# First attention: TensorE's order of two first-pass units, two score products, the sums of two groups back, two score products

## The chip, the cores and the metric

The kernel runs on one core of one Trainium2 chip. The metric is the device time of one execution in microseconds (us); three runs of the kernel before gave 2953.74, 2964.94 and 2966.27, median 2964.94. Engines: PE is TensorE, DVE is VectorE, ACT is ScalarE, POOL is GpSimd, SP is SyncE, which only issues transfers here. PEld is PE's loading of the stationary operand, which may run beside matmuls.

## The reference

Eight residual blocks follow each other on x of 4 x 1024 x 128. The change lies in the first one, a softmax attention with 16 heads of 8 channels per batch (64 heads in all), whose scores get a bias that depends on the distance between query and key:

```
scores = jnp.einsum('bhqd,bhkd->bhqk', q, k) * scale
attn = jax.nn.softmax(scores + bias, axis=-1)
out = jnp.einsum('bhqk,bhkd->bhqd', attn, v)
x = x + (out @ w_out + b_out)
```

The other blocks (two mixtures of experts, a retention, a second softmax attention over kept keys, two linear layers, an RWKV block) are untouched. The second attention matters for the reading: it is built like the first.

## The kernel before

The function `attention` (it starts at line 435) treats two heads at once, 32 pairs. Queries and keys are split into bf16 parts that stand on the partitions, so the bias is part of the products. A pair goes through two passes.

The **first pass** finds each query's largest score, which the second pass subtracts. It has 16 units (8 tiles of 128 queries, two heads). A unit, `first_pass(p, m)`, is two matmuls side by side on different rows of the array (lines 561 and 563) into one of two buffers of psA; DVE takes the negative maximum over 1024 keys (`maxima`, line 631) and frees the buffer by the semaphore a_taken. After the 16th, DVE writes the maxima as two bf16 columns (lines 637, 639), PE turns them (`turn_max`, line 570) through the same two buffers of psA, DVE copies the turned rows out (`shift_row`, line 647), and two transfers from SP put them among the query rows.

The **second pass** has 32 products per pair, `second_pass(p, c)` (line 580), keys on the partitions and 512 queries along the row, each into one of three buffers of psS. ACT takes the exponential (`exps`, line 674) into a ring of 16 slots e, which frees the psS buffer by e_ready. Four products (two heads, two halves of the queries) form group t of 128 keys, 8 groups per pair. `weighted(p, t)` (line 593) multiplies the four exponentials of a group with the values and a column of ones, in four products that sum over the groups in psO. After group 7, ACT copies psO out (`take_sums`, line 680) and SP stores it.

What sets the order: each engine runs its own program in the order in which the code issues it; semaphores tie them. PE's program is the loop that the change rewrites. Beside the second pass of pair p it runs the first pass of pair p+2. At the end of each pair PE waits until its own last score product is complete (s_ready) and adds one to pair_free, on which SP waits before it loads the inputs of a later pair into the same slot (lines 489 to 493, behind the store of the sums, line 518, in SP's order). The first unit of a pair also waits for these loads (loaded) and for the constant rows (features_rest); `weighted(p, 0)` also waits for the values (vh_ready, from POOL) and for ACT's copy of the pair before (ot_ready).

For the last two pairs no first pass is left, and PE runs the second pass alone. The second attention (`kept_attention`) has the same parts under the names ca_..., and there the wait for s_ready at a pair's end is followed by a first-pass unit (line 2210):

```
pe.wait_ge(s_ready, STEPS * (p + 1))
pe.sem_inc(pair_free, 1)
if p + 2 < PAIRS:
    first_pass(p + 2, 7)
```

Of the kernel before, what the change touches and what calls it, by code (L numbers as in the profile page):

```python
# [8 lines left out]
TILES = T // P  # L9
# [425 lines left out]
def attention(nc, env, st, QS, KS, KF, VTOK, sums, out_bias):  # L435
# [8 lines left out]
    PAIRS = HEADS // 2  # L444
    SLOTS = 4
    RING = 16
    CHUNKS = 4 * TILES
    UNITS = 2 * TILES
    SHIFT_AT = 96
    FULL_ROWS = SHIFT_AT + SHIFT_ROWS  # L450
    PART = 3 * HD
# [24 lines left out]

    order = [(m, 0) for m in range(UNITS)] + [("turn", 0)] + [(m, 1) for m in range(UNITS)]
    for p in range(PAIRS):
        order += [(m, p + 2) for m in range(2)] + [("turn", p + 1)] + [(m, p + 2) for m in range(2, UNITS)]
    uses = {x: n for n, x in enumerate(x for x in order if x[1] < PAIRS)}  # L480

    with nc.Block() as block:
        @block.sync
        def _(sp):
# [22 lines left out]
            for p in range(PAIRS):  # L507
                sp.wait_ge(a_taken, uses["turn", p] + 1)
                for r in range(SHIFT_ROWS):
                    sp.dma_start(qt[SHIFT_AT + r:SHIFT_AT + r + 1, p % SLOTS].rearrange("o r (a t) -> o (r a) t", a=TILES),  # L510
                                 mrow[r * 2 * TILES:(r + 1) * 2 * TILES, p % 2, :]).then_inc(shifted[p % 2], 16)
# [31 lines left out]
        @block.tensor  # L543
        def _(pe):
            def keep_warm(n):
                for _ in range(n):
                    pe.matmul(psO[:], env.identb[:], warm[:], start=True, stop=True)

            def psA_free(use):
                if use >= 2:  # L550
                    pe.wait_ge(a_taken, use - 1)

            def first_pass(p, m):
                u, use = p % SLOTS, uses[m, p]
                r, j = m // TILES, m % TILES
                if m == 0:
                    pe.wait_ge(loaded[u], LOADS * (p // SLOTS + 1))
                    pe.wait_ge(features_first if p == 0 else features_rest, 48)
                psA_free(use)
                tile = slice(j * P, (j + 1) * P)  # L560
                pe.matmul(psA[:, use % 2, 0:512], qt[0:2 * PART, u, r, tile], kt[0:2 * PART, u, r, 0:512],  # L561
                          start=True, stop=True)
                pe.matmul(psA[:, use % 2, 512:T], qb[64:64 + 2 * PART, u, r, tile], kb[64:64 + 2 * PART, u, r, 512:T],  # L563
                          start=True, stop=True).then_inc(a_ready, 1)

            def turn_max(p):
                use = uses["turn", p]
                pe.wait_ge(m2_ready, p + 1)
                psA_free(use)
                pe.transpose(psA[0:4 * TILES, use % 2, 0:P // 2].bitcast(BF16), m2[:, p % 2, :],  # L570
                             env.identb[:]).then_inc(a_ready, 1)

            def second_pass(p, c):
                u, n = p % SLOTS, CHUNKS * p + c
                if c == 0:
                    pe.wait_ge(shifted[p % 2], 16 * SHIFT_ROWS * (p // 2 + 1))
                if n >= 3:
                    pe.wait_ge(e_ready, n - 2)
                t, r, q = c // 4, c // 2 % 2, c % 2
                pe.matmul(psS[:, n % 3, :], kt[0:FULL_ROWS, u, r, t * P:(t + 1) * P],  # L580
                          qt[0:FULL_ROWS, u, r, q * 512:(q + 1) * 512], start=True, stop=True).then_inc(s_ready, 1)

            def weighted(p, t):
                n = CHUNKS * p + 4 * t
                pe.wait_ge(e_ready, n + 4)
                if t == 0:
                    pe.wait_ge(vh_ready, p + 1)
                    if p >= 1:
                        pe.wait_ge(ot_ready, p)
                for r in range(2):  # L590
                    for q in range(2):
                        at = 32 * (2 * r + q)
                        ins = pe.matmul(psO[at:at + 32, :], vh[:, p % 2, TILES * r + t, :], e[:, (n + 2 * r + q) % RING, :],  # L593
                                        start=(t == 0), stop=(t == TILES - 1))
                ins.then_inc(av_done, 1)

            pe.wait_ge(warm_ready, 1)
            pe.wait_ge(ones_ready, 1)
            keep_warm(30)
            for m in range(UNITS):  # L600
                first_pass(0, m)
                keep_warm(2)
            turn_max(0)
            for m in range(UNITS):
                first_pass(1, m)
                keep_warm(2)
            for p in range(PAIRS):
                for c in range(CHUNKS):
                    second_pass(p, c)
                    if c == 3 and p >= 1:  # L610
                        weighted(p - 1, TILES - 1)
                    if c == 4 and p + 1 < PAIRS:
                        turn_max(p + 1)
                    if c % 4 == 1 and p + 2 < PAIRS:
                        first_pass(p + 2, c // 2)
                        first_pass(p + 2, c // 2 + 1)
                    if c >= 7 and c % 4 == 3:
                        weighted(p, (c - 7) // 4)
                pe.wait_ge(s_ready, CHUNKS * (p + 1))
                pe.sem_inc(pair_free, 1)  # L620
            weighted(PAIRS - 1, TILES - 1)

        @block.vector
        def _(dve):
            dve.memset(warm[:], 1.0).then_inc(warm_ready, 1)
            dve.memset(kt[SHIFT_AT:P], 1.0).then_inc(ones_ready, 1)

            def maxima(p, m):
                use = uses[m, p]
                dve.wait_ge(a_ready, use + 1)  # L630
                dve.tensor_reduce(partial[:, p % 2, m:m + 1], psA[:, use % 2, :], AX.X, ALU.max,  # L631
                                  negate=True).then_inc(a_taken, 1)

            def shift_parts(p):
                dve.wait_ge(a_taken, uses[UNITS - 1, p] + 1)
                high = m2[:, p % 2, 0:2 * TILES]
                dve.tensor_copy(high, partial[:, p % 2, :]).then_inc(own_d, 1)
                dve.wait_ge(own_d, p + 1)
                dve.tensor_tensor(m2[:, p % 2, 2 * TILES:4 * TILES], partial[:, p % 2, :], high,
                                  ALU.subtract).then_inc(m2_ready, 1)  # L640
# [7 lines left out]

            for m in range(UNITS):
                maxima(0, m)  # L650
# [16 lines left out]
        @block.scalar  # L667
        def _(act):
            def exps(p, c):
                n = CHUNKS * p + c  # L670
                act.wait_ge(s_ready, n + 1)
                if c % 4 == 0 and n >= RING:
                    act.wait_ge(av_done, (n - RING) // 4 + 1)
                act.activation(e[:, n % RING, :], psS[:, n % 3, :], ACT.Exp).then_inc(e_ready, 1)  # L674

            def take_sums(p):
                act.wait_ge(av_done, TILES * (p + 1))
                if p >= 2:
                    act.wait_ge(stored[p % 2], 16 * (p // 2))
                act.activation(ot[:, p % 2, :], psO[:], ACT.Copy).then_inc(ot_ready, 1)  # L680

            for p in range(PAIRS):
                for c in range(CHUNKS):
                    exps(p, c)
                    if c == 4 and p >= 1:
                        take_sums(p - 1)
            take_sums(PAIRS - 1)

# [1313 lines left out]
def kept_attention(nc, env, i, st, QS, KV, LASTD, sums):  # L2002
# [20 lines left out]
    WIDTH = 2 * SECOND_AT  # L2023
    SHIFT_AT = 96
    FULL_ROWS = SHIFT_AT + SHIFT_ROWS
    q_rows = SPLITS * HD
# [52 lines left out]
    with nc.Block() as block:  # L2079
        @block.sync  # L2080
        def _(sp):
# [26 lines left out]
            for p in range(PAIRS):  # L2108
                sp.wait_ge(a_taken, uses["turn", p] + 1)
                for r in range(SHIFT_ROWS):  # L2110
                    sp.dma_start(qt[SHIFT_AT + r:SHIFT_AT + r + 1, p % SLOTS].rearrange("o r (a t) -> o (r a) t", a=TILES),
                                 mrow[r * 2 * TILES:(r + 1) * 2 * TILES, p % 2, :]).then_inc(shifted[p % 2], 16)
# [533 lines left out]
def softmax_block_a(nc, env, i):  # L2646
# [3 lines left out]
    with Stage(nc, "aw") as sw:  # L2650
# [28 lines left out]
        with Stage(nc, "aa") as st:  # L2679
            attention(nc, env, st, QS, KS, KF, VTOK, sums, bo[:])  # L2680
# [34 lines left out]
```

## Time and profile before

| | us |
|---|---|
| median of three runs | 2964.94 |
| the profiled execution's own time | 2962.11 |
| its span, first to last instruction | 2960.3 |
| PE busy in the span (13752 matmuls) | 1976.9 |
| DVE busy | 1748.0 |
| ACT busy | 1249.0 |
| the maxima, line 631 (512) | 601.9 |
| the exponentials, line 674 (1024) | 553.7 |
| score products, line 580 (1024) | 316.0 |
| weighted sums, line 593 (2048 records) | 273.7 |
| first pass, lines 561 and 563 (512 each) | 160.6 each |

The mean granted clock of PE over the span is 0.828 of full speed; it has two levels, 1.2 and 2.4 GHz. The first attention's second pass runs from 238 to 918 us of the span. In a timeline row stand the start, the length from the first start to the last end, the engine, the line, the operation with its output and inputs, and how many instructions were merged into the row (x2); a bracket gives the engine's idle time before it and what ended it. Matmuls overlap: the length of one is its latency, and what it takes from PE is the distance from its start to the next start. A line-593 row has eight records because each product of f32 operands is recorded twice.

### The profile page before, as it was taken

What the parts mean: (1) busy time and instruction counts of PE and PEld (TensorE: products, weight loads), DVE (VectorE), ACT (ScalarE), POOL (GpSimd) and SP (SyncE); (2) the same over time, 40 slices, a digit from 0 to 9 for tenths busy, and PEclk for the clock granted to TensorE, in tenths of its full rate; (3) what the DMA queues carried; (4) which work ended last, traced back from release to release, by engine and by line L of the source; (5) the groups of instructions that cost most, each with busy time, mean ns of one, the idle gap of its engine ahead of it and who ended that gap; (6) DMA issues with size and microseconds to landing.
All of it is one profiled execution on the core that took longest, in us unless ns stands there. A gap on an engine that the chain in (4) does not pass through costs nothing. (4 is left out here: it accounts for less than half of the span.)

```text
span 2960.3 us, 39365 instructions
## 1 busy us (share of the span) xinstructions
PE 1976.9 (67%) x13752; PEld 943.6 (32%) x13752; DVE 1748.0 (59%) x3276; ACT 1249.0 (42%) x2471; POOL 879.7 (30%) x1122
## 2 busy tenths in 40 slices
PE   0349999999996207775874037746069999647913
PEld 0212222222223206664543026633012222335613
DVE  2658999999982571112753731125868788454853
ACT  0206888888883103233551013313006666314721
POOL 0100000000000116672741037751245554022942
PEclk9779999999998558897885569977569999868956
DMA  4241121222211302230002012224102222000001
GB/s 130 85 137 44 48 72 48 67 52 63 56 39 53 100 13 41 41 45 13 2 2 57 1 18 44 46 36 156 40 11 59 68 67 69 31 1 1 2 0 29
DMA packets 136172, 139.78 MB, mean 47 GB/s; under 512 B 25296, under 2 KB 90961, under 8 KB 135985
## 3 DMA queue, kind: packets, MB, share of 16 engines
q1 hardware_dynamic: 107248, 118.04, 14.2%
q0 software_dynamic: 28736, 19.30, 4.8%
q8 instruction: 111, 1.82, 0.2%
q14 instruction: 77, 0.62, 0.1%
HBM read 69.01 MB, written 67.73 MB: 46 GB/s over the span
## 5 line engine op out<-in xcount | busy, mean ns | idle before, releaser
L631 DVE TENSOR_REDUCE aa_partial<-aa_psA 128x1 f32<-128x1024 f32 x512 | 601.9, 1219 | 70.0 <-PE aa_psA L563 70.0
L674 ACT ACTIVATE aa_e<-aa_psS 128x512 f32<-128x512 f32 x1024 | 553.7, 597 | 184.2 <-PE aa_psS L580 182.9
L580 PE MATMUL aa_psS<-aa_qt,aa_kt 98*128 98x512 bf16 x1024 | 316.0, 386 | 3.9 <-ACT aa_e L674 3.9
L593 PE MATMUL aa_psO<-aa_e,aa_vh 128*32 128x512 f32 x2048 | 273.7, 606 | 0.5 <-ACT aa_ot L680 0.4
L2347 DVE TENSOR_REDUCE ca_partial<-ca_psA 128x2 f32<-128x784 f32 x256 | 240.8, 971 | 43.5 <-PE ca_psA L2212 38.2
L2404 ACT ACTIVATE ca_e<-ca_psS 128x512 f32<-128x512 f32 x384 | 204.8, 600 | 81.1 <-PE ca_psS L2229 80.9
L2152 POOL DMA_INDIRECT ca_g<-c_records,ca_idxT x192 | 182.1, 949 | 147.9 <-DVE ca_idxT L2342 76.8
L536 POOL COPY aa_vh<-aw_vtok 128x144 f32<-128x144 f32 x32 | 10.1, 317 | 677.8 <-PE aa_psO L593 677.7
L561 PE MATMUL aa_psA<-aa_kt,aa_qt 48*128 48x512 bf16 x512 | 160.6, 387 | 5.5 <-DVE aa_partial L631 5.5
L563 PE MATMUL aa_psA<-aa_kb,aa_qb 48*128 48x512 bf16 x512 | 160.6, 387 | 0.0
L580 PEld LDWEIGHTS aa_psS<-aa_qt,aa_kt 98*128 98x128 bf16 x1024 | 62.1, 97 | 287.1 <-ACT aa_e L674 254.8
L1426 DVE TENSOR_TENSOR f1e_yg<-f1e_psY,fw_b 128x256 f32<-128x256 f32 x32 | 13.6, 424 | 191.9 <-PE f1e_psY L1318 174.9
L1426 DVE TENSOR_TENSOR f2e_yg<-f2e_psY,fw_b 128x256 f32<-128x256 f32 x32 | 13.6, 425 | 190.0 <-PE f2e_psY L1318 173.4
L1285 POOL DMA_INDIRECT f_total<-f1e_yg,f_idxT x64 | 102.4, 1600 | 60.8 <-DVE f1e_yg L1430 44.5
L1285 POOL DMA_INDIRECT f_total<-f2e_yg,f_idxT x64 | 102.4, 1600 | 55.3 <-DVE f2e_yg L1430 36.4
L2229 PE MATMUL ca_psS<-ca_qt,ca_kt 98*128 98x512 bf16 x384 | 116.3, 385 | 1.2 <-ACT ca_e L2404 0.6
L1378 ACT ACTIVATE f2e_xg<-f2e_psG 128x256 f32<-128x256 f32 x32 | 12.3, 383 | 231.3 <-PE f2e_psG L1298 231.3
L1271 POOL DMA_INDIRECT f2e_g<-f_normed,f_idxT x64 | 63.8, 996 | 137.2 <-POOLq L84 118.0
L2252 PE MATMUL ca_psO<-ca_e,ca_vh 128*32 128x512 f32 x768 | 102.3, 605 | 0.6 <-ACT ca_e L2404 0.5
L1378 ACT ACTIVATE f1e_xg<-f1e_psG 128x256 f32<-128x256 f32 x32 | 12.3, 383 | 209.5 <-PE f1e_psG L1298 209.5
L561 PEld LDWEIGHTS aa_psA<-aa_kt,aa_qt 48*128 48x128 bf16 x512 | 47.3, 93 | 146.9 <-issue 93.8
L1271 POOL DMA_INDIRECT f1e_g<-f_normed,f_idxT x64 | 65.6, 1025 | 91.5 <-issue 90.9
(500 smaller groups left out, 3978.9 us busy)
## 6 DMA issues: line engine op xcount, KB each, us to landing
aa_qt<-a_q_parts SPq DMA_DIRECT2D x32, 384.0 KB
a_sums<-aa_ot SPq DMA_DIRECT2D x32, 256.0 KB, 2.1
c_sums<-ca_ot SPq DMA_DIRECT2D x32, 256.0 KB, 2.0
c_records<-cq_rec SPq DMA_DIRECT2D x4, 1600.0 KB, 6.7
a_q_parts<-ar_part SPq DMA_DIRECT2D x24, 256.0 KB
a_q_parts<-aq_part SPq DMA_DIRECT2D x24, 256.0 KB, 3.2
a_k_parts<-aq_part SPq DMA_DIRECT2D x24, 256.0 KB, 3.5
aa_kt<-a_k_parts SPq DMA_DIRECT2D x64, 96.0 KB
```

The source lines that it names most:

```text
L561: pe.matmul(psA[:, use % 2, 0:512], qt[0:2 * PART, u, r, tile], kt[0:2 * PART, u, r, 0:512], start=True, stop=True)
L563: pe.matmul(psA[:, use % 2, 512:T], qb[64:64 + 2 * PART, u, r, tile], kb[64:64 + 2 * PART, u, r, 512:T], start=True, stop=True).then_inc(a ...
L580: pe.matmul(psS[:, n % 3, :], kt[0:FULL_ROWS, u, r, t * P:(t + 1) * P], qt[0:FULL_ROWS, u, r, q * 512:(q + 1) * 512], start=True, stop=Tru ...
L593: ins = pe.matmul(psO[at:at + 32, :], vh[:, p % 2, TILES * r + t, :], e[:, (n + 2 * r + q) % RING, :], start=(t == 0), stop=(t == TILES - 1))
L631: dve.tensor_reduce(partial[:, p % 2, m:m + 1], psA[:, use % 2, :], AX.X, ALU.max, negate=True).then_inc(a_taken, 1)
L674: act.activation(e[:, n % RING, :], psS[:, n % 3, :], ACT.Exp).then_inc(e_ready, 1)
L1271: pool.indirect_dma_start(g[:, n % AHEAD, f * D:(f + 1) * D], None, normed, bass.IndirectOffsetOnAxis(ap=idxT[:, e, f * B + b:f * B + b + ...
L1285: pool.indirect_dma_start(total, bass.IndirectOffsetOnAxis(ap=idxT[:, e, f * B + b:f * B + b + 1], axis=0), yg[:, n % 3, f * D:(f + 1) * D ...
L2152: pool.indirect_dma_start(g[:, u, r, f, :], None, KV, bass.IndirectOffsetOnAxis(ap=idxT[:, f, h:h + 1], axis=0)).then_inc(gathered[u], 16)
L2229: pe.matmul(psS[:, n % 3, :], kt[0:FULL_ROWS, u, key_columns(r, t)], qt[0:FULL_ROWS, u, r, q * 512:(q + 1) * 512], start=True, stop=True). ...
L2347: dve.tensor_reduce(partial[:, p % 2, 2 * m:2 * m + 2], psA[:, use % 2, :].rearrange("p (j k) -> p j k", j=2)[:, :, 0:COLS], AX.X, ALU.max ...
L2404: act.activation(e[:, c, :], psS[:, n % 3, :], ACT.Exp).then_inc(e_ready, 1)
```

## The change

Only `attention` changes. On PE, a round of the loop over groups issues two units of the first pass of pair p+2, two score products of group t, the weighted sums of two groups back (LAG = 2; for the first two groups those of the pair before), at group 0 the turn, and two more score products of group t. Before, the units came between the first two and the last two score products of a group, and the sums of one group back after all four. On ACT, the copy of the sums moves from behind the fifth exponential of the next pair to behind the seventh. No instruction is added or removed.

```diff
+    LAG = 2
...
             for p in range(PAIRS):
-                for c in range(CHUNKS):
-                    second_pass(p, c)
-                    if c == 3 and p >= 1:
-                        weighted(p - 1, TILES - 1)
-                    if c == 4 and p + 1 < PAIRS:
+                for t in range(TILES):
+                    if p + 2 < PAIRS:
+                        first_pass(p + 2, 2 * t)
+                        first_pass(p + 2, 2 * t + 1)
+                    second_pass(p, 4 * t)
+                    second_pass(p, 4 * t + 1)
+                    if t >= LAG:
+                        weighted(p, t - LAG)
+                    elif p >= 1:
+                        weighted(p - 1, TILES + t - LAG)
+                    if t == 0 and p + 1 < PAIRS:
                         turn_max(p + 1)
-                    if c % 4 == 1 and p + 2 < PAIRS:
-                        first_pass(p + 2, c // 2)
-                        first_pass(p + 2, c // 2 + 1)
-                    if c >= 7 and c % 4 == 3:
-                        weighted(p, (c - 7) // 4)
+                    second_pass(p, 4 * t + 2)
+                    second_pass(p, 4 * t + 3)
                 pe.wait_ge(s_ready, CHUNKS * (p + 1))
                 pe.sem_inc(pair_free, 1)
-            weighted(PAIRS - 1, TILES - 1)
+            for t in range(TILES - LAG, TILES):
+                weighted(PAIRS - 1, t)
...
-                    if c == 4 and p >= 1:
+                    if c == 6 and p >= 1:
                         take_sums(p - 1)
```

PE's program around the border between two pairs, before; the semaphores that a row waits for stand in brackets. The fourth row is the first instruction of the new pair, and the turn (line 570) comes in its second group:

```order
L580 MATMUL aa_psS<-aa_qt,aa_kt 128x512 [waits aa_e_ready] x2
L593 MATMUL aa_psO<-aa_e,aa_vh 32x512 [waits aa_e_ready]
L593 MATMUL aa_psO<-aa_e,aa_vh 32x512 x3
L580 MATMUL aa_psS<-aa_qt,aa_kt 128x512 [waits aa_s_ready,aa_e_ready,aa_shifted0]
L580 MATMUL aa_psS<-aa_qt,aa_kt 128x512 [waits aa_e_ready]
L561 MATMUL aa_psA<-aa_kt,aa_qt 128x512 [waits aa_a_taken,aa_features_rest,aa_loaded2]
L563 MATMUL aa_psA<-aa_kb,aa_qb 128x512
L561 MATMUL aa_psA<-aa_kt,aa_qt 128x512 [waits aa_a_taken]
L563 MATMUL aa_psA<-aa_kb,aa_qb 128x512
L580 MATMUL aa_psS<-aa_qt,aa_kt 128x512 [waits aa_e_ready] x2
L593 MATMUL aa_psO<-aa_e,aa_vh 32x512 [waits aa_e_ready]
L593 MATMUL aa_psO<-aa_e,aa_vh 32x512 x3
```

The same border in the changed kernel, whose lines are numbered one higher here (562 for 561, 581 for 580, 594 for 593, 571 for 570):

```order
L594 MATMUL aa_psO<-aa_e,aa_vh 32x512 x3
L581 MATMUL aa_psS<-aa_qt,aa_kt 128x512 [waits aa_e_ready] x2
L562 MATMUL aa_psA<-aa_kt,aa_qt 128x512 [waits aa_s_ready,aa_a_taken,aa_features_rest,aa_loaded2]
L564 MATMUL aa_psA<-aa_kb,aa_qb 128x512
L562 MATMUL aa_psA<-aa_kt,aa_qt 128x512 [waits aa_a_taken]
L564 MATMUL aa_psA<-aa_kb,aa_qb 128x512
L581 MATMUL aa_psS<-aa_qt,aa_kt 128x512 [waits aa_e_ready,aa_shifted0]
L581 MATMUL aa_psS<-aa_qt,aa_kt 128x512 [waits aa_e_ready]
L594 MATMUL aa_psO<-aa_e,aa_vh 32x512 [waits aa_e_ready]
L594 MATMUL aa_psO<-aa_e,aa_vh 32x512 x3
L571 MATMUL aa_psA<-main_identb,aa_m 32x128 [waits aa_a_taken,aa_m2_ready]
L581 MATMUL aa_psS<-aa_qt,aa_kt 128x512 [waits aa_e_ready] x2
```

The wait for s_ready now stands before a first-pass unit, right behind the score products that it waits for; before, a block of weighted sums stood between them. The turn has moved from between two score products to behind the weighted sums.

ACT's program from the first pair on, before, and then of the changed kernel (679 for 674, 685 for 680); x37 is the first pair's 32 exponentials and the next pair's first five:

```order
L674 ACTIVATE aa_e<-aa_psS 128x512 x37
L680 ACTIVATE aa_ot<-aa_psO 128x512
L674 ACTIVATE aa_e<-aa_psS 128x512 x32
L680 ACTIVATE aa_ot<-aa_psO 128x512
L674 ACTIVATE aa_e<-aa_psS 128x512 x32
```

After:

```order
L679 ACTIVATE aa_e<-aa_psS 128x512 x39
L685 ACTIVATE aa_ot<-aa_psO 128x512
L679 ACTIVATE aa_e<-aa_psS 128x512 x32
L685 ACTIVATE aa_ot<-aa_psO 128x512
L679 ACTIVATE aa_e<-aa_psS 128x512 x32
```

Each copy of the sums stands two exponentials later. DVE's, POOL's and SP's programs keep their order.

## Rows read from the trace of the kernel before

**Rows 1.** Windows: stretch, its length, busy (count) of PE PEld DVE ACT POOL, clock, DMA, GB/s.

```profile
400.00:500.00 100.00, 100.00 (x609) 22.65 (x605) 90.42 (x91) 83.20 (x156) 3.90 (x6) 1.00 0.21 53
```

**Rows 2.** Page, costliest groups (busy, mean ns, idle before, releaser); waits table (us, times, longest).

```profile
L631 DVE TENSOR_REDUCE aa_partial<-aa_psA 128x1 f32<-128x1024 f32 x512 | 601.9, 1219 | 70.0 <-PE aa_psA L563 70.0
...
PEld aa_psO L593 <- ACT aa_e L674: 89.6, 210, 1.0
```

**Rows 3.** Timeline of one group inside a pair, all engines.

```profile
509.55 2.16 ACT L674 ACTIVATE aa_e<-aa_psS 128x512 f32<-128x512 f32 x4 [0.45 <-PE aa_psS L580]
...
509.66 0.39 PE L561 MATMUL aa_psA<-aa_kt,aa_qt 48*128 48x512 bf16 x1
...
509.88 0.38 PE L561 MATMUL aa_psA<-aa_kt,aa_qt 48*128 48x512 bf16 x1
...
510.09 2.36 DVE L631 TENSOR_REDUCE aa_partial<-aa_psA 128x1 f32<-128x1024 f32 x2 [0.27 <-PE aa_psA L563]
...
510.19 0.61 PE L580 MATMUL aa_psS<-aa_qt,aa_kt 98*128 98x512 bf16 x2
...
510.73 1.06 PE L593 MATMUL aa_psO<-aa_e,aa_vh 128*32 128x512 f32 x8
...
511.73 0.60 PE L580 MATMUL aa_psS<-aa_qt,aa_kt 98*128 98x512 bf16 x2
...
512.27 0.39 PE L561 MATMUL aa_psA<-aa_kt,aa_qt 48*128 48x512 bf16 x1
```

**Rows 4.** Second attention: timeline at a pair's end; who waited for psS; a window.

```profile
2296.77 0.39 PE L2239 MATMUL ca_psS<-ca_qt,ca_kt 98*8 98x512 bf16 x2
...
2297.32 0.32 PE L2210 MATMUL ca_psA<-ca_kt,ca_qt 24*128 24x392 bf16 x1 [0.16 <-PE ca_psS L2239]
...
PE ca_psA L2210: 4.8, 30
...
2300.00:2350.00 50.00, 49.27 (x407) 13.17 (x406) 39.98 (x55) 35.38 (x67) 27.45 (x38) 1.00 0.29 77
```

**Rows 5.** Timeline from one pair's border to the next, the turn and the copy.

```profile
516.97 0.61 PE L580 MATMUL aa_psS<-aa_qt,aa_kt 98*128 98x512 bf16 x2
...
517.51 0.39 PE L561 MATMUL aa_psA<-aa_kt,aa_qt 48*128 48x512 bf16 x1
...
518.60 1.07 PE L593 MATMUL aa_psO<-aa_e,aa_vh 128*32 128x512 f32 x8
...
519.60 0.39 PE L580 MATMUL aa_psS<-aa_qt,aa_kt 98*128 98x512 bf16 x1
...
519.92 0.23 PE L570 MATMUL aa_psA<-main_identb,aa_m 128*32 128x128 bf16 x1
...
520.08 0.39 PE L580 MATMUL aa_psS<-aa_qt,aa_kt 98*128 98x512 bf16 x1
...
520.42 0.09 PEld L561 LDWEIGHTS aa_psA<-aa_kt,aa_qt 48*128 48x128 bf16 x1 [0.25 <-DVE aa_partial L631]
...
520.52 0.59 ACT L680 ACTIVATE aa_ot<-aa_psO 128x512 f32<-128x512 f32 x1
...
538.75 0.39 PE L561 MATMUL aa_psA<-aa_kt,aa_qt 48*128 48x512 bf16 x1
```

**Rows 6.** Timeline of the last two pairs: the sums waiting for the copy.

```profile
881.44 0.59 ACT L680 ACTIVATE aa_ot<-aa_psO 128x512 f32<-128x512 f32 x1
...
882.18 1.07 PE L593 MATMUL aa_psO<-aa_e,aa_vh 128*32 128x512 f32 x8 [0.19 <-ACT aa_ot L680]
```

**Rows 7.** Traffic of the transfers, 40 slices of 480 to 560 us.

```profile
GB/s 265 180 41 0 0 0 0 0 8 0 174 297 110 0 0 0 0 0 8 0 5 325 193 55 0 0 0 0 0 8 0 134 261 151 32 0 0 0 0 0
```

**Rows 8.** The first pair: timeline rows of PE and DVE, and a window.

```profile
244.29 1.94 PE L593 MATMUL aa_psO<-aa_e,aa_vh 128*32 128x512 f32 x8
...
247.26 2.36 DVE L631 TENSOR_REDUCE aa_partial<-aa_psA 128x1 f32<-128x1024 f32 x2 [1.79 <-PE aa_psA L563]
...
244.00:246.00 2.00, 2.00 (x9) 0.20 (x8) 1.47 (x2) 1.06 (x2) 0.00 (x0) 0.50 0.02 3
```

## The prediction, made before the changed kernel ran

> F stands for one unit of the first pass (lines 561 and 563), S for one second-pass product (line 580), W for the weighted sums of one group (line 593, four products), T for the turn (line 570); S(4t) is the first product of group t, W(t) the sums that read group t's exponentials.
>
> **What bounds the kernel now.** The change touches the first attention alone, 238 to 918 us of the span, so I read first the busy times by stretch [rows 1]: from 300 to 870 us every 100 us look alike, with PE called 100 of 100 us busy, DVE 90.4 and ACT 83 to 84, at a granted clock of 1.00. Then the groups by line [rows 2]: DVE idles before its maxima and every such gap is ended by PE; of PE the waits table says that W's weight loads stood 89.6 us behind ACT's exponentials. That last row must not be believed before the order of time is read. There [rows 3] one group is F F S S W S S, and F comes again 2.61 us later (509.66, 512.27; from 509.66 to 517.51 [rows 5] three groups, 2.617 each). PE's gaps from start to start are: F to F 0.22, F to S 0.31, S and S together 0.54, W 1.00, S and S 0.54, sum 2.61. So PE is full and its own length is the period; DVE's pair of maxima takes 2.36 and starts 0.43 after the first F, ACT's four exponentials take 2.16 and then wait 0.45 for the next S. DVE is close behind, though: its second maximum ends 0.43 + 2.36 = 2.79 after F, and the second F of the next group, which needs that buffer, starts 0.05 later, which is where 2.617 instead of 2.61 comes from. As for W: the exponentials that the W of 513.35 (one period after 510.73) reads are the four that end at 509.55 + 2.16 = 511.71, 1.6 us earlier. W waits for nobody; the row of 89.6 us names the last event, not a delay.
>
> **The change part by part.** *The order inside a group.* Before, a round is S S F F S S W; after, F F S S W S S. Read as a ring, with F F first, both are F F S S W S S. What differs is the number of the group: the F F now come two S earlier against the second pass, and W reads exponentials that are older still. Neighbours on PE are the same, so all seven gaps stay, the sum stays 2.61, and DVE's and ACT's chains keep their distance. W's older input removes no wait, since there was none. Worth: 0 for some 240 groups.
>
> *The end of a pair.* Here the ring is cut. PE waits until its last S of the pair is complete and then frees the pair. Before, W(6) stands between that S and the wait, and S after W, at 516.97, is not late: from the F of 512.27 to that of 517.51 are 5.24, two ordinary groups [rows 3, 5]. So it was free. After, the last S is followed at once by the wait and by F of the next pair, with everything behind it in PE's queue. The first attention shows no such wait, but the later attention does [rows 4]: its last S products start at 2296.77, are complete at 2297.16, and the F behind the same pair of statements starts at 2297.32, 0.16 of PE idle, 30 times in 4.8 us. So F starts 0.39 + 0.16 = 0.55 after the last S instead of 0.27: 0.28 lost per pair. Bounds: a plain wait on one semaphore costs 0.05 (DVE to F, above), which makes it 0.17; F at a pair's head has two more satisfied waits in front of it (loads, features) than the row of the later attention, and if each costs what the two extra instructions there cost, (0.16 - 0.05)/2 = 0.055, it is 0.39. I take 0.28, the row that shows the very statements. The Trainium skill ("Advanced Engine Details and Errata", section Network/Comms) gives 50 to 100 ns for a sequencer's reading of a semaphore; an estimate by that page, four reads after the 0.39, would make the loss 0.32 to 0.52, and the time 2973 to 2979. No run here shows the price of one read.
>
> *The turn.* Before [rows 5], T sits between two S: 519.60, 519.92, 520.08, and the next F, at 520.42, waits for DVE; from F to F this round is 517.51 to 520.42 = 2.91. After, T follows W: on PE 0.22 + 0.31 + 0.54 + 1.05 (W's 1.00, and 0.05 more as S to T is 0.32 where S to S is 0.27) + 0.16 + 0.54 = 2.82, on DVE 0.43 + 2.36 + 0.05 = 2.84; the later decides. Gain 0.07; between 0 and 0.10.
>
> *The copy of the sums.* It moves from behind the fifth exponential to behind the seventh, as W(7) of the previous pair now follows two S later; W(0) still follows one group behind and needs that copy. From W(7), 518.60, to the copy's end is 520.52 + 0.59 = 521.11, so 2.51. Where the trace shows W(0) waiting for it, W starts 0.15 after the copy's end (881.44 + 0.59 = 882.03, then 882.18) [rows 6]: 2.66 after W(7), against 2.62 in PE's own round, which no longer contains T. Loss 0.04; between 0 and 0.15 (the W of rows 6 stood 0.19).
>
> *Transfers.* The copy ends 2.84 + 1.07 (F F S S before W(7)) + 2.51 = 6.4 us after the pair's first F, where it was 521.11 - 517.51 = 3.6; SP's store, the loads for the pair three ahead and the row of maxima queue behind it in one order. Their traffic starts behind the copy, in the slice from 520 us on, and is over by 528, within 7 us of the copy's end at 521.11 [rows 7]; F of that pair comes at 538.75, 17.6 us after the copy, after the change 21.5 - 6.4 = 15. Still covered by 8 us. POOL's copy of the values, once per pair, has a whole pair's time too.
>
> *Start and end.* At the start no W stands in the second group of pair 0; before, one did, at a granted clock of 0.50 (1.2 GHz), took 1.94, and DVE then idled 1.79 for F [rows 8]. I count -1.5, between -1.8 and +1. At the end two more S and a W are left once F is exhausted: 0.54 + 1.00 = +1.5, between 0 and 2. Together 0.
>
> *Sum.* 0.28 - 0.07 + 0.04 = 0.25 per pair. It applies to the 29 borders behind which an F follows: 29 x 0.25 = +7.2 us. The profiled execution took 2962.1 (span 2960.3), so 2969.3 on its terms; the median of the three runs is 2.8 above it, hence **2972**. The low ends give 0.17 - 0.10 + 0 = 0.07, +2 us; the high ends 0.39 - 0 + 0.15 = 0.54, and 2 more for the ends, +18 us. All low or all high ends at once are unlikely.
>
> **The rivals.** *A, DVE covers the gap: no change, 2965.* For it: DVE is busy 90.4 of 100 us [rows 1], the closest to full but for PE, and behind a pair's last maximum it has the two small operations on the maxima to do, so that it isn't ready for the new F at once; what of the 0.28 falls into that costs nothing, and if DVE set the pace all of it would. Against it: DVE is held up by PE in every group [rows 2, 3], and in the rest of the pair nothing gives the time back. 16%. The Trainium skill ("Perfetto Trace Analysis", section Identifying the Most-Contended Engine) would decide for this rival: there the busiest engine binds, and PE is judged by its weight loads instead of its matmuls, which makes DVE the bound. The trace disagrees in the releasers of DVE's gaps.
> *B, W did wait: faster.* If the 89.6 us [rows 2] were real, two groups of distance would remove all of them: 2965 - 90 = 2875. Against it the 1.6 us worked out above. This is also the case in which the change does what its name suggests; by the ring it changes nothing there. 4%.
> *C, the restart is dear: slower.* If behind the wait the whole queue of PE starts late, the waits of F being taken one after another, then from 0.51 per pair on (14.8 / 29) it is slower by over 0.5%; that needs F 0.81 after the last S or later, three times the ordinary 0.27. At 0.9 it is 0.63 - 0.03 = 0.60 per pair, +17, 2982. The later attention's 0.55 speaks against it, the two further waits for it. 8%.
> *D, the clock falls at the pair border: slower.* The trace has one such stretch, 244 to 246 us [rows 8], and DVE lost 1.79 us by it; at each of 29 borders that is +52, 3017. In the later attention, with 0.16 of idle PE at each border, the granted clock stays 1.00 [rows 4]. 2%.
>
> **How the numbers follow.** My forecast has 70%, A 16, B 4, C 8, D 2. What a measurement here can tell from no change is about 0.5%, 14.8 us. My forecast and A lie within it, but for the forecast's high end beyond 2979.7, 2 in 100: faster 4%, same 84%, slower 12%. The range holds A and the forecast: from 2959 (A's 2965 less half of the 12.5 us over which the three runs spread) to 2982 (C).
>
> **What would show it.** In the trace after, right inside the group: F every 2.62 us, W with no wait. Right at the border: F about 0.55 after the last S with PE idle some 0.16 before it, released by PE's own S, about 29 times, and the pair's period 21.49 where it is 21.24 now (517.51 to 538.75) [rows 5]. F behind T 2.84 after the first F. W(0) starting 0.15 after the copy's end. A border gap of 0.27 would confirm A, one over 0.81 C; a group period other than 2.62 would overthrow the ring argument, and with it the forecast.

## The result and the profile after

Twenty runs of the changed kernel gave a median of 2978.24 us (2969.52 to 2994.07), twenty of the kernel before beside them 2964.60. The ratio is 1.0046, interval 1.0028 to 1.0064: about 13.6 us slower, between 8 and 19. The prediction was 2972, range 2959 to 2982, with a loss of 7 us, less than 0.5%, as the most likely case. The sign holds, the loss stays under 0.5%, and the time lies in the range, which would have held no change as well; the effect is about twice the one that was worked out. The profiled execution of after took 2984.99, its span is 2983.2 (before 2962.11 and 2960.3), clock 0.824 (0.828).

Two profiled spans differ by more than the change, so the first attention is measured by itself: from its first F to the start of the last copy of the sums. Before, 200.41 to 918.27, 717.9 us; after, 202.53 to 931.95, 729.4, which is 11.6 more. From that copy to the end of the span after takes 2051.3 us, before 2042.0. But this stretch, which the change does not touch, takes 2040 to 2058 us in the traces of the experiments below, with either order on PE, so its 9 us are scatter and not the change.

Page of after: busy times; the groups of the maxima and of the exponentials; then one row of the waits table for 300 to 870 us and a window (stretch, length, busy of PE PEld DVE ACT POOL, clock, DMA, GB/s).

```profile
PE 1987.1 (67%) x13752; PEld 946.5 (32%) x13752; DVE 1750.3 (59%) x3276; ACT 1249.5 (42%) x2471; POOL 879.7 (29%) x1122
...
L636 DVE TENSOR_REDUCE aa_partial<-aa_psA 128x1 f32<-128x1024 f32 x512 | 602.1, 1219 | 77.7 <-PE aa_psA L564 77.7
L679 ACT ACTIVATE aa_e<-aa_psS 128x512 f32<-128x512 f32 x1024 | 553.7, 597 | 195.8 <-PE aa_psS L581 192.1
...
PEld aa_psO L594 <- ACT aa_e L679: 77.7, 183, 0.4
...
400.00:500.00 100.00, 98.25 (x604) 21.77 (x600) 89.61 (x87) 82.31 (x154) 3.91 (x6) 1.00 0.27 64
```

The work is the same: as many matmuls, maxima of the same length. What grew is idle time on the followers, DVE's from 70.0 to 77.7 [rows 2], and PE, which was called busy for 100.00 us of 100 [rows 1], is called busy for 98.25, at the same clock of 1.00. The label of 89.6 us in front of W [rows 2], which two groups of distance should have emptied if it had been a wait, still stands there with 77.7 in the stretch 300 to 870 (79.7 there before).

Timeline of PE around two borders between pairs, after (start, length, engine, line, operation; the bracket is idle time and its end):

```profile
501.99 0.60 PE L581 MATMUL aa_psS<-aa_qt,aa_kt 98*128 98x512 bf16 x2
502.93 0.37 PE L562 MATMUL aa_psA<-aa_kt,aa_qt 48*128 48x512 bf16 x1 [0.33 <-DVE aa_partial L636]
...
503.47 0.60 PE L581 MATMUL aa_psS<-aa_qt,aa_kt 98*128 98x512 bf16 x2
504.00 1.07 PE L594 MATMUL aa_psO<-aa_e,aa_vh 128*32 128x512 f32 x8
504.88 0.22 PE L571 MATMUL aa_psA<-main_identb,aa_m 128*32 128x128 bf16 x1
505.04 0.61 PE L581 MATMUL aa_psS<-aa_qt,aa_kt 98*128 98x512 bf16 x2
505.77 0.39 PE L562 MATMUL aa_psA<-aa_kt,aa_qt 48*128 48x512 bf16 x1
...
508.38 0.39 PE L562 MATMUL aa_psA<-aa_kt,aa_qt 48*128 48x512 bf16 x1
...
508.94 0.60 PE L581 MATMUL aa_psS<-aa_qt,aa_kt 98*128 98x512 bf16 x2
509.50 1.07 PE L594 MATMUL aa_psO<-aa_e,aa_vh 128*32 128x512 f32 x8
...
511.03 0.39 PE L562 MATMUL aa_psA<-aa_kt,aa_qt 48*128 48x512 bf16 x1
...
523.58 0.61 PE L581 MATMUL aa_psS<-aa_qt,aa_kt 98*128 98x512 bf16 x2
524.49 0.37 PE L562 MATMUL aa_psA<-aa_kt,aa_qt 48*128 48x512 bf16 x1 [0.30 <-DVE aa_partial L636]
```

A row x2 gives the start of its first S. The second one shows alone in a window that opens after the first has ended; here it is for the S in front of the F of 517.51 before [rows 5], and then for the two borders of after:

```profile
517.20 0.38 PE L580 MATMUL aa_psS<-aa_qt,aa_kt 98*128 98x512 bf16 x1
...
502.21 0.38 PE L581 MATMUL aa_psS<-aa_qt,aa_kt 98*128 98x512 bf16 x1
...
523.81 0.38 PE L581 MATMUL aa_psS<-aa_qt,aa_kt 98*128 98x512 bf16 x1
```

So the second S starts 0.23 after the first, and the ordinary distance from it to F is 0.31 (517.20 to 517.51). At the two borders F stands 0.71 and 0.68 behind the last S, a gap of 0.37 to 0.40 beyond the ordinary; over 26 borders the mean is 0.38. (The prediction and the expectations below halve the 0.54 that two S take: they put the last S 0.04 later and count 0.27 where 0.31 is ordinary, and 0.64 to 0.67 for this border. The gap beyond the ordinary is the same.) The bracket names DVE's maxima as its end, but those were over; the wait in front of this F is for PE's own S, so the label is again that of the last event known. The two borders are 21.56 apart; before, 517.51 to 538.75 was 21.24 [rows 5]. Behind the border an ordinary group follows (505.77 to 508.38), and one with W(0), which starts 0.56 instead of 0.54 behind S.

DVE at the same border:

```profile
502.95 0.17 DVE L644 TENSOR_TENSOR aa_m<-aa_partial,aa_m 128x16 bf16<-128x16 f32 x1
503.36 2.36 DVE L636 TENSOR_REDUCE aa_partial<-aa_psA 128x1 f32<-128x1024 f32 x2 [0.24 <-PE aa_psA L564]
```

DVE's last small operation ends at 503.12, and it idles 0.24 for the late F: it covers a part of the gap only.

The 11.6 us by place: 29 borders with a period of 21.568 instead of 21.245 (means of 25 and 26 pairs), 0.32 each, are 9.4. From the last F to the last copy 43.58 instead of 41.99 (876.28 to 918.27 before, 888.37 to 931.95 after) are 1.6. From the second F of the second-pass stretch to the ninth, 12.55 instead of 12.07 (240.00 to 252.07 before, 242.24 to 254.79 after), are 0.5.

### The profile page after: what moved, and what is told of

It reads as the page before. It is cut to its first block and busy times, and to the rows that moved or that the text cites. A ratio compares the mean times of both kernels' runs of the same rounds, so it can differ in the third digit from the quotient of the medians.

```text
span 2983.2 us, 39365 instructions
## 1 busy us (share of the span) xinstructions
PE 1987.1 (67%) x13752; PEld 946.5 (32%) x13752; DVE 1750.3 (59%) x3276; ACT 1249.5 (42%) x2471; POOL 879.7 (29%) x1122
## 5 line engine op out<-in xcount | busy, mean ns | idle before, releaser
L636 DVE TENSOR_REDUCE aa_partial<-aa_psA 128x1 f32<-128x1024 f32 x512 | 602.1, 1219 | 77.7 <-PE aa_psA L564 77.7
L1431 DVE TENSOR_TENSOR f2e_yg<-f2e_psY,fw_b 128x256 f32<-128x256 f32 x32 | 13.6, 424 | 197.4 <-PE f2e_psY L1323 180.4
L1431 DVE TENSOR_TENSOR f1e_yg<-f1e_psY,fw_b 128x256 f32<-128x256 f32 x32 | 13.6, 424 | 190.0 <-PE f1e_psY L1323 181.9
```

## The experiments

The theory is that the border between pairs costs, because PE waits for its own last S with F right behind, and that nothing else in the new order does. The rivals: the place of the sums or of the turn does something too; DVE sets the pace and covers the gap (A); W did wait (B).

**The changed kernel once more**, as a yardstick beside the next three.

> The changed kernel once more, beside the others on one chip. Border theory (PE stands still behind its last score product of a pair, because the wait for s_ready now has nothing in front of it to hide it): from the last score product to the first unit of the next pair 0.64 to 0.67, pair period 21.56, time about 11.5 above the kernel before (29 borders x 0.32 = 9.3, some 2 at the two ends). Rival (the 0.4% came from stages outside the attention and is scatter): period as before, 21.24, or time within 5 of the kernel before.

It gave 1.0044 (1.0027 to 1.0061), period 21.564, the attention 729.1 us long. The effect is steady.

**Only the wait, put back behind sums.** The changed order stays; the wait for s_ready and the release of the pair move behind the first W of the next pair:

```diff
+                    if t == 0 and p >= 1:
+                        pe.wait_ge(s_ready, CHUNKS * p)
+                        pe.sem_inc(pair_free, 1)
...
-                pe.wait_ge(s_ready, CHUNKS * (p + 1))
-                pe.sem_inc(pair_free, 1)
```

> The changed order, but the wait for s_ready and the increment of pair_free moved behind the next weighted sums, those of group 6, in group 0 of the next pair. Border theory: the first unit starts 0.27 after the last score product as in every group, period 21.24 or a little less, PE idle at the border gone, time 9 below the changed kernel and 2 above the kernel before. Rival order (what costs is that the first-pass units come two score products earlier, or the turn behind the sums): period stays 21.5, time stays 11 to 14 above.

Ratio 1.0007 (0.9989 to 1.0025), period 21.27, the attention 720.5 us, 2.6 above before. PE at a border there:

```profile
518.95 0.60 PE L581 MATMUL aa_psS<-aa_qt,aa_kt 98*128 98x512 bf16 x2
519.48 0.39 PE L562 MATMUL aa_psA<-aa_kt,aa_qt 48*128 48x512 bf16 x1
...
521.46 0.22 PE L571 MATMUL aa_psA<-main_identb,aa_m 128*32 128x128 bf16 x1
...
522.40 0.39 PE L562 MATMUL aa_psA<-aa_kt,aa_qt 48*128 48x512 bf16 x1 [0.18 <-DVE aa_partial L637]
```

The last S starts at 519.17 and F stands 0.31 behind it, the ordinary distance, with no idle time, and the border's 9.4 us are gone but for 29 x 0.025 = 0.7. The rest of the new order is worth what start and end cost. But F to F over the turn is 2.92 here, as before (2.91), not the 2.84 of after: the gain on the turn went with the gap.

**Only the wait, in the old order.** The kernel before, with wait and release in front of the pair's last W instead of behind it:

```diff
+                    if c == CHUNKS - 1:
+                        pe.wait_ge(s_ready, CHUNKS * (p + 1))
+                        pe.sem_inc(pair_free, 1)
                     if c >= 7 and c % 4 == 3:
                         weighted(p, (c - 7) // 4)
-                pe.wait_ge(s_ready, CHUNKS * (p + 1))
-                pe.sem_inc(pair_free, 1)
```

> The kernel before, with one thing changed: the wait for s_ready and the increment of pair_free stand in front of the last weighted sums of a pair instead of behind them. Border theory: these sums start 0.55 to 0.65 after the last score product instead of 0.27, period 21.24 + 0.28 to 0.38, time 9 to 12 above the kernel before over 31 borders, although the order of all matmuls is the old one. Rival order: no change, since the order is untouched.

It gave 1.0047 (1.0028 to 1.0067), and once more, with runs of its own beside it:

> The kernel before with the wait for s_ready in front of the last sums of a pair, once more: its first trace has an attention 5.5 longer than before (period 21.42), its timed runs were 14 longer (8 to 20). Border theory: 5 to 6, so a ratio of 1.002; if the runs stay at 1.004 or over, something outside the attention's trace takes the rest.

1.0035 (1.0018 to 1.0053). Both traces agree with each other: period 21.42, the attention 723.5 us in both, 5.6 more than before. PE at a border:

```profile
519.08 0.60 PE L580 MATMUL aa_psS<-aa_qt,aa_kt 98*128 98x512 bf16 x2
519.83 1.06 PE L593 MATMUL aa_psO<-aa_e,aa_vh 128*32 128x512 f32 x8
```

The last S starts at 519.30, W 0.53 behind it instead of 0.31: 0.22 for the wait. So one moved statement makes a gap in the old order too. It is smaller than the 0.28 to 0.38 expected and than that of after, where more waits stand in line behind the one for S (next experiment but one). By their ratios these runs lie 14 and 10 us above the kernel before; the trace explains 5.6. The low ends are 8 and 5 us: the first interval leaves the 5.6 out, the second just holds it. The stretch behind the attention, 2043.5 and 2050.4 us in the two traces, scatters as in the others, and what the rest is stays open.

**Only the distance of the sums.** The kernel before with W two groups back and the copy behind the ninth exponential; the wait stays behind a W:

```diff
-                    if c == 3 and p >= 1:
-                        weighted(p - 1, TILES - 1)
+                    if c in (3, 7) and p >= 1:
+                        weighted(p - 1, TILES - 2 + c // 4)
...
-                    if c >= 7 and c % 4 == 3:
-                        weighted(p, (c - 7) // 4)
+                    if c >= 11 and c % 4 == 3:
+                        weighted(p, (c - 11) // 4)
```

> The kernel before, with one thing changed: the weighted sums are those of two groups back (and ACT's copy of the sums stands four exponentials later). Ring argument: the sums waited for nothing, so group 2.62, pair period 21.24, time within 3 of the kernel before (one more block of sums, about 1, at the end). Rival B (the 89.6 us that the waits table puts to the sums behind the exponentials were real): up to 90 faster.

1.0009 (0.9987 to 1.0030), period 21.267, the attention 719.5 us, 1.7 more: 0.6 over the borders (0.02 each), 0.6 behind the last F, where one more W is left, and 0.5 at the start, where a second group has no sums, as in after. Exponentials that are a group older win nothing. Rival B is false, and the 89.6 us in the waits table were a label.

**The two waits for the loads, out of the border.** The changed kernel with the waits for loads and constant rows moved in front of the last two S of the pair before, where PE doesn't stand still:

```diff
-                if m == 0:
+                if m == 0 and p < 3:
                     pe.wait_ge(loaded[u], LOADS * (p // SLOTS + 1))
...
+                    if t == TILES - 1 and p + 3 < PAIRS:
+                        pe.wait_ge(loaded[(p + 3) % SLOTS], LOADS * ((p + 3) // SLOTS + 1))
+                        pe.wait_ge(features_rest, 48)
                     second_pass(p, 4 * t + 2)
```

> The changed kernel with the two waits of a pair's first unit for loads and constant rows moved in front of the last two score products of the pair before, so that only s_ready, the increment and a_taken stand between the last score product and the unit, as in the second attention. Theory that each satisfied wait behind the blocking one costs about 0.05: the unit starts 0.54 after the last score product instead of 0.65, period 21.45 instead of 21.56, 3 below the changed kernel. Rival (the restart has one price, whatever stands behind it): 0.65 and 21.56 stay.

```profile
519.38 0.60 PE L581 MATMUL aa_psS<-aa_qt,aa_kt 98*128 98x512 bf16 x2
520.13 0.37 PE L562 MATMUL aa_psA<-aa_kt,aa_qt 48*128 48x512 bf16 x1
```

Last S at 519.60, F 0.53 behind it, the same 0.22 beyond the ordinary as with one wait in the old order. The period falls to 21.406, by 0.16, the attention to 724.5 us, 4.9 less than after. So the two waits, satisfied long ago, cost 0.16 at the border, 0.08 each and not the 0.05 expected, and nothing in their new place. The ratio, 1.0005 (0.9984 to 1.0027), is +1.5 us with 8 at its high end; the trace's +6.7 lies within it.

**Four satisfied waits more at the border.** The changed kernel with waits for four semaphores that were set long before, in front of F:

```diff
                 pe.sem_inc(pair_free, 1)
+                if p + 3 < PAIRS:
+                    pe.wait_ge(features_first, 48)
+                    pe.wait_ge(warm_ready, 1)
+                    pe.wait_ge(ones_ready, 1)
+                    pe.wait_ge(vh_ready, 1)
```

> The changed kernel with four more waits, all long satisfied, between the increment of pair_free and a pair's first unit. Theory of 0.05 per wait: the unit starts 0.86 after the last score product, period 21.77, time 6 above the changed kernel. Rival (one price for the restart): 0.65, 21.56, no change against it.

```profile
502.06 0.60 PE L581 MATMUL aa_psS<-aa_qt,aa_kt 98*128 98x512 bf16 x2
503.18 0.37 PE L562 MATMUL aa_psA<-aa_kt,aa_qt 48*128 48x512 bf16 x1 [0.52 <-DVE aa_partial L641]
```

F 0.89 after the last S (502.29), the period 21.777, 0.21 longer than after; the attention 735.3 us, 17.4 above before; 1.0076 (1.0044 to 1.0109). Four waits cost 0.21, 0.05 each, and nothing hides them: the period grows by all of it. In a line, as means over 26 borders: 0.22 beyond the ordinary with one wait behind that for S, 0.38 with three, 0.59 with seven.

**The turn alone.** The kernel before with T behind the pair's first W, as in the change; one run:

```diff
-                    if c == 4 and p + 1 < PAIRS:
+                    if c == 3 and p + 1 < PAIRS:
                         turn_max(p + 1)
```

> The kernel before, with one thing changed: the turn stands directly behind the weighted sums, one score product earlier, as in the changed kernel. Expected from the trace after: the third unit starts 2.84 after the first one of the pair instead of 2.91, period 21.17, attention 2 shorter; if the turn's place is worth nothing, 2.91 and 21.24 stay.

```profile
518.57 0.39 PE L561 MATMUL aa_psA<-aa_kt,aa_qt 48*128 48x512 bf16 x1
...
521.48 0.39 PE L561 MATMUL aa_psA<-aa_kt,aa_qt 48*128 48x512 bf16 x1 [0.19 <-DVE aa_partial L631]
```

2.91 from F to F, as before, period 21.24, the attention 717.8 us, as before; the run took 2973.62 us beside a median of 2970.37. Where T stands is worth nothing by itself. F waits here for DVE, and DVE started this round late by its two small operations: its first maximum stands 0.51 behind F. In after it is F that starts late, DVE's delay falls into that gap, and the maximum stands 0.43 behind F (502.93 to 503.36).

Beside a gap the place of T does count. The early wait in the old order and the changed kernel with its load waits ahead have the same gap of 0.22, and T in the old and in the new place. The border's F, its maxima and the third unit in the first of them, then the third unit in the second, whose border F stood at 520.13:

```profile
521.37 0.39 PE L561 MATMUL aa_psA<-aa_kt,aa_qt 48*128 48x512 bf16 x1
...
521.80 2.36 DVE L632 TENSOR_REDUCE aa_partial<-aa_psA 128x1 f32<-128x1024 f32 x2
...
524.24 0.39 PE L561 MATMUL aa_psA<-aa_kt,aa_qt 48*128 48x512 bf16 x1
...
522.97 0.39 PE L562 MATMUL aa_psA<-aa_kt,aa_qt 48*128 48x512 bf16 x1
```

DVE is on time in both. In the old order the round takes 2.87, and PE's own work sets it: F comes 0.08 behind the end of the maxima, not 0.05. In the new order it takes 2.84. So of the 0.07, 0.04 is DVE's delay, which the gap hides, and 0.03 is T's place, which counts only once that delay is gone.

**Half of the maxima.** To see whether DVE sets the pace: the kernel before, with maxima over 512 of the 1024 keys, all else as it was; one run:

```diff
-                dve.tensor_reduce(partial[:, p % 2, m:m + 1], psA[:, use % 2, :], AX.X, ALU.max,
+                dve.tensor_reduce(partial[:, p % 2, m:m + 1], psA[:, use % 2, 0:512], AX.X, ALU.max,
```

> The kernel before with DVE's maxima taken over 512 of the 1024 keys, so the value subtracted is a smaller one; DVE's work per unit falls from 1.22 to about 0.65. Theory that PE's own length is the period: the group goes from 2.617 to 2.61 and no lower, pair period 21.1 to 21.2, attention 1 to 4 shorter. Rival A (DVE sets the pace and would hide a gap of PE): the group falls towards ACT's 2.2 to 2.4, the time by 50 or more.

The run took 2953.72 us beside a median of 2963.27. A window and two rows of PE:

```profile
400.00:500.00 100.00, 100.00 (x616) 19.78 (x612) 50.95 (x89) 83.58 (x157) 3.58 (x5) 1.00 0.27 65
...
509.48 0.39 PE L561 MATMUL aa_psA<-aa_kt,aa_qt 48*128 48x512 bf16 x1
...
512.09 0.39 PE L561 MATMUL aa_psA<-aa_kt,aa_qt 48*128 48x512 bf16 x1
```

DVE is busy 51 of 100 us instead of 90.4, and the group is 2.61 instead of 2.617, the period 21.145 instead of 21.245: PE's own length is the period, and all that DVE adds to it is 0.10 per pair. (The attention is 16 us shorter, 13 of them before the first copy: 10 in the first passes of two pairs, which run without a second pass beside them and where DVE does set the pace, and 3 from the first S on, where the half clock of the start does not appear.)

**A shorter PE.** The other way round: e and vh in bf16, so that W takes half the products and PE no longer bounds. The sums are formed from bf16 values here:

```diff
-    e = st.sb("e", [P, RING, 512])
-    vh = st.sb("vh", [P, 2, 2 * TILES, 32])
+    e = st.sb("e", [P, RING, 512], BF16)
+    vh = st.sb("vh", [P, 2, 2 * TILES, 32], BF16)
```

> The kernel before with the exponentials and the values of the weighted sums in bf16 instead of f32, which rounds both to 8 bits; each product is then one pass of PE. Theory that PE's own length is the period: the sums take about 0.25 to 0.35 instead of 1.00, the group falls to DVE's and ACT's length of 2.3 to 2.4, pair period 18.7 to 19.5, time 50 to 70 below the kernel before. Rival A (DVE sets the pace): the group stays at 2.6 and the time within 10.

```profile
500.00:600.00 100.00, 100.00 (x349) 14.92 (x347) 70.06 (x69) 63.55 (x118) 0.96 (x3) 0.50 0.15 35
...
504.54 0.62 PE L593 MATMUL aa_psO<-aa_e,aa_vh 128*32 128x512 bf16 x4
505.08 1.03 PE L580 MATMUL aa_psS<-aa_qt,aa_kt 98*128 98x512 bf16 x2
...
506.70 2.35 DVE L631 TENSOR_REDUCE aa_partial<-aa_psA 128x1 f32<-128x1024 f32 x2 [1.09 <-PE aa_psA L563]
```

1.0665 (1.0629 to 1.0701), slower by 197 us where 50 to 70 faster was expected. The granted clock is 0.50, 1.2 GHz, from 242 us to the end of the attention. S S take 0.97 (504.54 + 0.54 = 505.08 to the next F at 506.05) instead of 0.54, the group 3.45, and DVE idles 1.09 in each. W is shorter, 0.54, and all else on PE is longer. The test of rival A fell with the clock; the row on the maxima above had to decide it.

**The start, kept at full clock.** The changed kernel with four extra matmuls on constant data in each of the first two groups of the first pair, where W is missing; one run:

```diff
                     second_pass(p, 4 * t + 1)
+                    if p == 0 and t < LAG:
+                        keep_warm(4)
```

> The changed kernel with four idle products of the warming kind in each of the first two groups of pair 0, between the first two score products and what follows them. If the half clock of the first groups is what made DVE idle 2.31 there, the granted clock stays 1.00 from 240 to 260 us, the fifth unit comes within 5.0 of the second one and the seventh within 7.7 (9.87 in the changed kernel), attention about 2 shorter. If not, 9.9 stays or it gets longer by the added products.

Two windows of the changed kernel, and the first of them in this one:

```profile
244.00:248.00 4.00, 3.71 (x15) 0.90 (x14) 3.39 (x5) 3.05 (x7) 0.00 (x0) 0.68 0.01 2
248.00:252.00 4.00, 4.00 (x14) 0.47 (x12) 2.31 (x2) 1.47 (x4) 0.00 (x0) 0.50 0.01 4
```

```profile
244.00:248.00 4.00, 3.92 (x22) 0.96 (x20) 3.98 (x4) 3.09 (x7) 0.00 (x0) 1.00 0.03 6
...
246.56 1.06 PE L594 MATMUL aa_psO<-aa_e,aa_vh 128*32 128x512 f32 x8
```

With the clock at 1.00 the first W takes 1.06 instead of the 1.93 that the changed kernel shows there, and from the second F to the seventh it is 7.92 us (240.17 to 248.09) instead of 9.87. The attention is 727.3 us, 2.1 less than after, with the same period of 21.567; the run took 2969.15 us beside a median of 2963.27. The start is a matter of the clock, separate from the border.

## Why the prediction was right, and where it missed

**The ring.** Right. The group stays at 2.62 with W on older exponentials, and the sums' distance alone is worth nothing.

**The border, predicted +0.28, measured +0.38.** Right in place and mechanism: one moved wait undoes it in the new order and makes it in the old. The term was mis-sized, and its 0.10 x 29 = 3 us are more than half of the 4.4 by which the trace's 11.6 exceed the 7.2. I took the row of the later attention as it stood, because it shows the same statements. But F at a pair's head has two more satisfied waits in front of it, and those cost 0.16 together. I had put them at 0.055 each and into the high bound, 0.39, when the code said that they stand there. The row itself was good: F 0.55 behind the last S there, 0.53 here when one wait is left. What I took off it was too small, 0.27 as half of what two S take, where the trace has 0.31 from the second S to F; the row alone makes 0.24, near the 0.22 of one wait here. So the high bound was hit by two errors that cancel. The Trainium skill ("Advanced Engine Details and Errata", section Network/Comms) gives 50 to 100 ns for reading a semaphore; 0.05 and 0.08 agree with it, and the estimate by that page, a loss of 0.32 to 0.52, holds the measured 0.38.

**The turn, predicted -0.07.** The size is there, F 2.84 behind the border's F (502.93 to 505.77), but by luck. My sum let PE's 2.82 and DVE's 2.84 race over T's new place, and took the 2.91 of before as if T's place had made it. It was DVE's late start, and with T moved and no gap 2.91 stays. What removes that delay is the border's gap; T's place then adds 0.03. It is rival A's mechanism in small: DVE's delay covered 0.04 of the 0.38 by itself and 0.07 with T's place, a fifth.

**The copy, predicted +0.04.** W(0) stands 0.02 to 0.03 later. Right. **The transfers** stayed covered: F stands 0.68 to 0.71 behind the last S at all 26 borders, and with the wait for the loads put before the last two S the period fell, so the loads were there.

**Start and end, predicted -1.5 and +1.5.** The end is right, +1.6. The start is wrong, +0.5. I assumed that without the slow W [rows 8] the half-clock stretch would go. It moved and grew: from 244 to 246, where W took 1.94, to past 246, with 0.50 all through 248 to 252, and the W there, at 249.28, takes 1.93 as well. Fewer matmuls at the start had made PE less busy, not more. With the clock held at 1.00 the stretch from the second F to the ninth takes 10.53 instead of the 12.07 of before, which is the -1.5 that I counted: the step that failed is the clock, not the sum. These 2.0 us are the second part of the miss.

**The rivals.** A is false as a bound: with DVE at 51% the group is 2.61. B is false. C, the dear restart, had its point of decision at 0.81 from the last S to F; counted as there, 0.65 lies between it and the forecast's 0.55, and four more waits reach 0.85. Its mechanism, the waits of F taken one after another, is what made the border dearer than forecast; its size is not reached. D did not occur at the borders, where the clock is 1.00 with PE idle for 0.3. The Trainium skill ("Perfetto Trace Analysis", section Identifying the Most-Contended Engine) would have named DVE the bound; the run with half of the maxima speaks against it.

**The sum again**, with what was measured: (0.376 - 0.075 + 0.024) x 29 = 9.4 by the means over the pairs, and 9.4 by the period; with 0.5 and 1.6, 11.5. That is the trace's 11.6, within the timed 13.6 (8 to 19).

## What to carry to other kernels

A wait for an engine's own last instruction was free here with one block of other work, the 1.0 us of W, in its queue between the two; reordering a loop can take that work away without touching the wait, so look at what stands right in front of each wait at the loop's ends. Satisfied waits cost nothing inside a full queue here, but behind a real stop each one was paid, so put those for loads and constants in front of work, not behind the stop. Add idle gaps from start to start before believing an occupancy or a label of who was waited for: here a label of 89.6 us was worth nothing.

## What the runs showed of the hardware that was not expected

Taking work off a full PE can make it slower. With bf16 sums the trace calls PE busy for 100.00 us of 100 all the same, but the granted clock is 0.50 from 242 us to the end of the attention and the kernel takes 197 us more. It fell where the kernel before falls too, in the first pair; there it was back at 1.00 by 248 us, here it never came back. The f32 sums before, with twice the products per group, ran at 1.00.

A pause of PE in the warm part costs nothing of the clock: 0.3 idle at each of 29 borders, 0.52 with four more waits, at 1.00 throughout. In the first pair, two groups without their sums brought it to 0.50 for over 4 us, and eight matmuls on constants kept it at 1.00 there.

A satisfied wait on PE costs 0.05 to 0.08 us once the queue stands still, 0.16 for two and 0.21 for four more.
